# A linear-attention and feed-forward block: one attention tile product per head instead of two, with q copied through DRAM

### What does this kernel compute?

```python
def cosformer(x, Wq, bq, Wk, bk, Wv, bv, Wo, bo):      # 16 heads of 16 columns
    q, k = relu(x @ Wq.T + bq), relu(x @ Wk.T + bk)    # split into heads
    v = x @ Wv.T + bv
    q_ = concat([q * sin, q * cos], -1)                # sin, cos of the position, 32 columns
    k_ = concat([k * sin, k * cos], -1)
    kv = einsum('nld,nlm->ndm', k_, v)
    z = 1 / maximum(einsum('nld,nd->nl', q_, k_.sum(1)), 1e-4)
    return merge_heads(einsum('nld,ndm->nlm', q_, kv) * z[:, :, None]) @ Wo.T + bo

def ffn(x, k0, k1, k2, s0, s1, s2):                    # k0, k1, k2 boolean: weights +1 and -1
    h = relu(s0 * (concat([x, -x], -1) @ sign(k0))) * 2    # 512 -> 1024
    h = relu(s1 * (h @ sign(k1))) * 2                      # 1024 -> 1024
    return s2 * (h @ sign(k2))                             # 1024 -> 256

x = x + layernorm(cosformer(layernorm(x), ...))        # x: 2 batches of 4096 rows of 256
x = x + layernorm(ffn(layernorm(x), ...))
```

### What was edited?

One tile of 32 by 32 now serves one head: its 32 rows are the sin and the cos half of one head's q, and its 32 columns are 16 columns of numerators and 16 equal columns of denominators. So sin and cos need no second product, and numerators and denominators come out of one: 16 instructions instead of 32. For that each head's 16 rows of q must stand twice among the partitions; q is stored twice to a DRAM tensor and loaded back as `q_dup`. The four PSUM banks then hold numerators and denominators in mixed half tiles. ScalarE copies the even ones out under a mask (`keep_even`), VectorE merges the odd ones in and folds the denominators of four banks into one tile (`merge`, `even_den`), takes one reciprocal of it, and spreads it by two shuffles. The rows of Wo are permuted to match. The matrices of the heads (`hm`) are built by copies, a shuffle and masked adds.

Beside this, x of chunk 1 is loaded early into a second buffer (`fo`), with its own transposed halves; the first chunk's q weights have a semaphore of their own, and the last k/v tile of chunk 0 comes after the transposes of chunk 1. The sums of chunk 8 stand ahead of the feed-forward of chunk 0, and ScalarE takes k/v of chunk 10 ahead of other work.

```diff
-    rows = np.tile(by.transpose(1, 0, 3, 2).reshape(NB, 2 * CH), (B, 1))
+    row = np.tile(by.transpose(1, 0, 3, 2).reshape(NB, 2, 1, CH), (B, 1, HD, 1)).reshape(NCH, PW, CH)
+    rows = np.tile(row, (1, P // PW, 1))
     cols = np.ascontiguousarray(by.transpose(2, 1, 3, 0)).reshape(P, NB * T * 2)
     ident = np.eye(P, dtype=np.float32)
-    r, c = np.arange(P)[:, None] % PW, np.arange(PW)[None, :]
-    mask = (r // HD == c // HD).astype(np.float32)
+    r = np.arange(P) % PW
+    mask = np.stack([r // 8 == n for n in range(4)] + [r < HD, r >= HD], axis=1).astype(np.float32)
...
+def merged_rows():
+    k, c, r = np.meshgrid(np.arange(KE), np.arange(P // PW), np.arange(PW), indexing="ij")
+    turn = np.where(r < HD, k, KE + k)
+    return (k * P + (c - turn) % (P // PW) * PW + r).reshape(-1)
...
-        q_all = sb("q_all", [P, KE, L])
+        q_st = sb("q_st", [P, KE, CH])
+        q_dup = sb("q_dup", [P, 2, KE, CH])
...
+        hm = sb("hm", [P, 2, KE, PW])
+        ssb = sb("ssb", [P, KE, 2, 3 * HD])
+        ssw = sb("ssw", [P, KE, 2, 3 * HD])
...
+        num_e = sb("num_e", [P, KE, CH])
+        den = sb("den", [P, CH])
+        rec = sb("rec", [P, KE, CH])
...
+        q_rows = nc.dram_tensor("q_rows", [NCH, 2 * P, KE * CH], F32, kind="Internal").ap()
...
+        x_1 = fo
...
+        def halves(a):
+            return (att_hi, att_lo) if isinstance(a, int) and a == 1 else (xt_hi, xt_lo)
...
             def load_rows(c):
-                src = rows_d[bass.ds(c, 1), :].to_broadcast([P, 2 * CH])
+                src = pick(rows_d, c)
                 after(sp, s_qs, c * KE)
                 after(sp, s_qc, c * KE)
-                sp.dma_start(pos_rows[:].rearrange("p s c -> p (s c)"), src).then_inc(s_rows, 16)
+                sp.dma_start(pos_rows[:], src).then_inc(s_rows, 16)
+                rows_c = pick(q_rows, c).rearrange("(g e r) f -> e g r f", e=2, r=PW)
+                sp.wait_ge(s_qst, c * 32 + 32)
+                for e in range(2):
+                    sp.dma_start(q_dup[:, e].rearrange("p k c -> p (k c)"), rows_c[e]).then_inc(s_qd, 16)
+            def store_q(a):
+                rows_a = pick(q_rows, a).rearrange("(m t r) f -> t m r f", t=2, r=HD)
+                sp.wait_ge(s_q, a * KE + KE)
+                for t in range(2):
+                    sp.dma_start(rows_a[t], q_st[:].rearrange("p k c -> p (k c)")).then_inc(s_qst, 16)
...
-            sp.dma_start(wq_f, wq_t.rearrange("(k p) f -> p k f", p=P)).then_inc(s_first, 16)
+            sp.dma_start(wq_f, wq_t.rearrange("(k p) f -> p k f", p=P)).then_inc(s_wqf, 16)
+            sp.dma_start(bq_col[:], bq.rearrange("(k p) -> p k", p=P), allow_slow_non_contiguous=True).then_inc(s_wqf, 16)
+            sp.dma_start(x_1[:].rearrange("p t e -> p (t e)"), x_c[1]).then_inc(s_xa, 16)
...
             load_x(2)
+            store_q(0)
             load_rows(0)
             load_xr(0)
             for a in range(3, 6):
                 load_x(a)
+                store_q(a - 2)
...
-            def attend(c, dens=wp):
-                for s in range(2):
-                    for d in range(4):
-                        head, bank_d = ((kvn, yp[0]), (kvn, yp[1]), (kvd, dens[0]), (kvd, dens[1]))[d]
-                        h = d % 2
-                        for i in range(P // PW):
-                            rows, cols = i * PW, (i + d) % (P // PW) * PW
-                            last = nc.tensor.matmul(
-                                bank_d[cols:cols + PW, :], head[rows:rows + PW, h, s, :],
-                                qsc[side(c)][rows:rows + PW, s, h, :], start=s == 0, stop=s == 1,
-                                tile_position=(rows, cols))
+            def attend(c, odd=wp):
+                for d, bank_d in enumerate((yp[0], yp[1], odd[0], odd[1])):
+                    for i in range(P // PW):
+                        rows, cols = i * PW, (i + d) % (P // PW) * PW
+                        last = nc.tensor.matmul(
+                            bank_d[cols:cols + PW, :], hm[rows:rows + PW, d // 2, d % 2, :],
+                            qsc[side(c)][rows:rows + PW, d // 2, d % 2, :], start=True, stop=True,
+                            tile_position=(rows, cols))
                 last.then_inc(s_atp, 1)
...
+            pe.wait_ge(s_xtl, 1)
+            project_kv(0, 0, wide, lambda: pe.wait_ge(s_xtl, KE))
+            project_kv(0, 1, wide)
+            pe.wait_ge(s_wlo, 2)
+            project_q(0)
+            project_kv(0, 2, wide)
+            pe.wait_ge(s_q, KE)
+            transpose_x(1)
+            project_kv(0, 3, wide)
+            project(1)
...
-            pe.wait_ge(s_kvt, 1 * 3)
+            pe.wait_ge(s_kvt, 2)
...
             pe.wait_ge(s_ob, KE)
             project_kv(NB + 1, 2, late, direct=1)
             project_kv(NB + 1, 3, late, direct=1)
-            pe.wait_ge(s_den, 8)
+            pe.wait_ge(s_nm, 4)
             project_q(NB + 1, acc)
             pe.wait_ge(s_kv, NB * T + 2)
             transpose_x2(0)
+            pe.wait_ge(s_q, (NB + 2) * KE)
+            open_acc()
+            sums(NB)
             pe.wait_ge(s_ffw, 6)
             pe.wait_ge(s_x2l, KE)
             pe.wait_ge(s_kv, NB * T + T)
             for n in range(8):
                 hidden(0, n, w0, x2_hi, x2_lo, KE)
             layer1(0, 0)
-            pe.wait_ge(s_q, (NB + 2) * KE)
-            open_acc()
-            sums(NB)
             layer1(0, 1)
-            pe.wait_ge(s_att, 2 * KE)
+            pe.wait_ge(s_den, 2 * G)
             scaled(2)
             attend(2)
             layer1(0, 2)
-            pe.wait_ge(s_den, 12)
+            pe.wait_ge(s_nm, 6)
             project_o(1)
             layer1(0, 3)
...
-                pe.wait_ge(s_den, c * G + 2 * G)
+                pe.wait_ge(s_nm, c * KE + 2 * KE)
                 project_kv(a, 0, wp, direct=2)
...
                 layer1(f, 7)
-                pe.wait_ge(s_att, c * KE + 2 * KE)
+                pe.wait_ge(s_den, c * G + 2 * G)
                 layer2(f, 0)
...
+            def keep_even(c):
+                act.wait_ge(s_atp, c + 1)
+                for k in range(KE):
+                    nc.scalar.activation(num_e[:, k, :], yp[k][:], ACT.Copy, scale=low_half).then_inc(s_ne, 1)
...
+            def keep_q(a, banks=wp):
                 for h in range(KE):
                     act.wait_ge(s_qp, a * KE + h + 1)
-                    nc.scalar.activation(q_all[:, h, bass.ds(pos * CH, CH)], banks[h][:], ACT.Relu,
-                                         bias=bq_col[:, h:h + 1]).then_inc(s_q, 1)
+                    if h == 0:
+                        after(act, s_qst, a * 32)
+                    nc.scalar.activation(q_st[:, h, :], banks[h][:], ACT.Relu, bias=bq_col[:, h:h + 1]).then_inc(s_q, 1)
...
+            act.wait_ge(s_wqf, 32)
+            nc.scalar.activation(wq_hi[:], wq_f, ACT.Copy).then_inc(s_whi, 1)
+            std(ln_a, 1)
+            norm_x(1, x_1)
+            keep_q(0)
+            split_x(1)
...
                 norm(ln_o, c, ob, ob, s_on)
+                keep_even(c + 1)
                 hidden(f, 10)
-                split_att(c + 1, 0)
                 scale_v(a, 0, pos, 2)
                 scale_v(a, 1, pos, 2)
                 hidden(f, 11)
                 std(ln_2, c)
                 norm(ln_2, c, ob, x1n, s_xn2)
                 scale_v(a, 2, pos, 2)
-                split_att(c + 1, 1)
                 hidden(f, 12)
                 scale_v(a, 3, pos, 2)
                 hidden(f, 13)
...
                     std(ln_a, a + 1)
                     norm_x(a + 1)
                 hidden(f, 14)
-                keep_q(a, pos)
+                keep_q(a)
                 hidden(f, 15)
                 if not last:
                     split_x(a + 1)
+                split_att(c + 1, 0)
+                split_att(c + 1, 1)
                 ff_end(f)
...
                 after(dve, s_atp, b * NB)
                 for h in range(KE):
                     sums = acc[h][:, 0:2 * VW].rearrange("p (s c) -> p s c", s=2)
-                    nc.vector.tensor_copy(k_sum[:, h, :, :], sums[:, :, PW:VW]).then_inc(s_sum, 1)
-                    nc.vector.tensor_tensor(kvn[:, h, :, :], sums[:, :, 0:PW],
-                                            mask[:].rearrange("p (o c) -> p o c", o=1).to_broadcast([P, 2, PW]),
-                                            ALU.mult).then_inc(s_kvt, 1)
-                dve.wait_ge(s_sum, (b + 1) * KE)
-                nc.vector.tensor_tensor(kvd[:].rearrange("p h s c -> p (h s) c"),
-                                        mask[:].rearrange("p (o c) -> p o c", o=1).to_broadcast([P, 2 * KE, PW]),
-                                        k_sum[:].rearrange("p h s o -> p (h s) o").to_broadcast([P, 2 * KE, PW]),
-                                        ALU.mult).then_inc(s_kvt, 1)
-            def q_cos(c, pos):
+                    heads = ssb[:, h].rearrange("p s (u c) -> p s u c", c=HD)
```

(208 more changed lines are left out.)

129 lines of the change are left out of this document (63 added, 66 removed).

### Where does the old version spend its time?

How to read it: one execution, slowest core, us unless ns; L and a number is a source line. 1 busy time by engine, 2 the same in 40 slices (tenths; PEclk the granted TensorE clock), 3 DMA queues, 4 the chain that set the end, 5 groups by cost and what they waited for, 6 DMA issues and landing times.

```text
span 968.5 us, 18322 instructions
## 1 busy us (share of the span) xinstructions
PE 951.6 (98%) x6901; PEld 564.3 (58%) x6901; DVE 654.8 (68%) x1418; ACT 424.0 (44%) x844; POOL 101.1 (10%) x126
## 2 busy tenths in 40 slices
PE   8999999899999999999999999999999999999997
PEld 5878655565656556565564646464655555555544
DVE  6897888659576694847658585858585858575333
ACT  4677554534435454344434343433334343434232
POOL 1110111002020100202002020202010111101000
PEclk9999999999999999999999999999999999999999
DMA  7121111120212102121110212121212121111010
GB/s 232 62 65 55 55 44 46 66 44 1 89 22 87 22 0 87 22 65 22 47 42 21 68 28 59 35 52 41 46 43 43 43 43 43 22 44 22 1 22 22
DMA packets 16868, 45.29 MB, mean 47 GB/s; under 512 B 3521, under 2 KB 6337, under 8 KB 16833
## 3 DMA queue, kind: packets, MB, share of 16 engines
q1 hardware_dynamic: 14672, 36.95, 11.7%
q0 software_dynamic: 2160, 7.87, 5.2%
HBM read 28.56 MB, written 16.25 MB: 46 GB/s over the span
## 4 chain that ended last, share of the span: by engine, by line
PE 93%; DVE 3%; ACT 2%; DMA 1%; issue 0%; POOL 0%; ACTq 0%; SPq 0%; DVEq 0%; POOLq 0%
PE ffp L366 39%; PE wp L366 17%; PE acc L366 15%; PE yp L366 13%; PE yp L450 3%; PE acc L419 2%; PE wp L470 1%; PE wp L384 1%; DMA xa<-x 1%; DVE att L1097 1%; PE wp L450 1%; ACT ob L735 0%; DVE ln_a_stats L980 0%; ACT v_f L761 0%; DVE ln_stats L980 0%
## 5 line engine op out<-in xcount | busy, mean ns | idle before, releaser
L366 PE MATMUL ffp<-h_hi,w 128*128 128x512 f16 x704 | 267.3, 380 | 0.0
L366 PE MATMUL ffp<-h_lo,w 128*128 128x512 f16 x704 | 266.8, 379 | 0.0
L975 DVE SCALAR_TENSOR_TENSOR h_lo<-ffp,h_hi 128x512 f16<-128x512 f32 x152 | 103.2, 683 | 169.9 <-ACT h_hi L786 169.9
L786 ACT ACTIVATE h_hi<-ffp 128x512 f16<-128x512 f32 x152 | 90.3, 594 | 188.8 <-PE ffp L366 188.0
L366 PE MATMUL acc<-h_hi,w 128*128 128x512 f16 x320 | 121.4, 379 | 0.0
L366 PE MATMUL acc<-h_lo,w 128*128 128x512 f16 x320 | 121.3, 379 | 0.0
L366 PEld LDWEIGHTS ffp<-h_hi,w 128*128 128x128 f16 x704 | 68.8, 98 | 89.0 <-issue 6.2
L366 PEld LDWEIGHTS ffp<-h_lo,w 128*128 128x128 f16 x704 | 69.0, 98 | 77.1
L366 PE MATMUL yp<-w,h_hi 128*128 128x256 f16 x496 | 110.3, 273 | 0.0
L366 PE MATMUL yp<-w,h_lo 128*128 128x256 f16 x496 | 110.2, 273 | 0.0
L1097 DVE RECIPROCAL att<-att 128x512 f32<-128x512 f32 x32 | 107.2, 3351 | 0.4
(11 more groups left out here) (208 smaller groups left out, 1671.5 us busy)
## 6 DMA issues: line engine op xcount, KB each, us to landing
pos_rows<-pos_rows_in SPq DMA_DIRECT2D x16, 512.0 KB, 4.5
x1n<-x SPq DMA_DIRECT2D x16, 512.0 KB, 3.3
xa<-x SPq DMA_DIRECT2D x15, 512.0 KB, 3.3
out<-x1n SPq DMA_DIRECT2D x15, 512.0 KB, 5.1
out<-fo POOLq DMA_DIRECT2D x15, 512.0 KB, 5.3
h_hi<-k SPq DMA_DIRECT2D x2, 512.0 KB, 9.2
xa<-x SPq DMA_DIRECT2D x2, 256.0 KB, 2.9
qsc<-wkv_t SPq DMA_DIRECT2D x1, 512.0 KB, 4.7
```

The lines of the kernel that those rows point to most:

```text
L366: return nc.tensor.matmul(dst, lhs, rhs, start=start, stop=stop)
L786: nc.scalar.activation(dst, hidden_bank(n, second)[:], ACT.Relu).then_inc(s_hh, 1)
L975: return nc.vector.scalar_tensor_tensor(out=dst, in0=src, scalar=scalar, in1=hi, op0=sign_op, op1=ALU.subtract)
```

### How long did it take before?

| | |
|---|---|
| median of 3 runs | 972.57 us (970.32 to 972.67) |
| profiled execution, its own time and its span | 970.52 us, span 968.5 us |
| TensorE products busy (PE) | 951.6 us, 98% of the span |
| VectorE (DVE), ScalarE (ACT), GpSimd (POOL) busy | 654.8, 424.0, 101.1 us |
| chain that ended last, share of TensorE | 93% |
| DMA | 45.29 MB, mean 47 GB/s |
| reciprocal of a 128x512 tile on VectorE | x32, 107.2 us together |
| qsc tiles times kvn or kvd (attention) | 1,024 product records of 32x32 weights and 512 columns |

### What did the forecast say?

The prediction took TensorE to bound the kernel: 972.6 us, less 18 for halved products and 3 at the start, plus 4 for new waits, gives 955.6, stated as 955 us with a range of 948 to 963.

### Did it help?

Change in run time: +0.68%.

The changed kernel takes 978.59 us (median of four runs, 976.95 to 979.44) against 972.48 us before (median of four runs now). The ratio is 1.0068 with a 95% interval of 1.0053 to 1.0084: slower by 6.1 us, where 955 us was forecast. The profiled execution took 979.44 us, with a span of 977.8 us. It is the longest of its four runs, and the profiled one of before is 2 us under its median, so the two traces lie 9.3 us apart (977.8 and 968.5 us) and the medians 6.1 us.

What follows compares the result with a forecast made beforehand.

Steps and rivals of the forecast that it cites:

- TensorE sets the time.: Whole kernel: TensorE busy 951.6 of 968.5 us, VectorE only 654.8, so the number of products counts.
- Halved products: 1.1 us a chunk, 18 us in all.: Attention blocks: halving the products of a 2.37 us block saves 1.1 us a chunk, 18 us over 16 chunks.
- The start: 3 us back.: First 25 us: of 5 us lost to idling and slower clock, 3 return with chunk 1's x in its own buffer.
- The merge's wait for ScalarE's copies: Six mixed chunks: the merge waits for masked copies behind the attention output's norm, about 0.4 us each, 2 us together.
- Early on the load of x of chunk 3 stands behind the round trip of q: Early chunks: this load behind q's DRAM round trip, plus the heads' matrices' longer chain at first hand-over, costs 2 us.
- The strongest way to the other side: All 16 chunks: q's round trip and copies cost TensorE 1.4 us each, slower clock behind; 976 us; slower given 4%.
- The sum.: Whole kernel: 972.6 less 18 and 3, plus 4 of new waits, gives 955.6 us; stated as 955.

### Why was the prediction wrong?

The forecast was 955 us, with 948 to 963 as its range; the changed kernel took 978.6 us against 972.5 before.

**The main cause.** The doubled q comes back from DRAM in loads whose outermost dimension is 4. The traces point to four of the 16 DMA engines for them: the DMA share falls to 0.25, at 104 GB/s, while an x load stands behind them in the same queue, and each such load has 4 packets beyond its 128 rows of data, where one of the same bytes as 128 consecutive rows has 16. So x of chunk 3 landed 17.8 us after its issue, and x of chunk 6 14.8 us after, where 3.3 was the median before. TensorE idled 14.06 and 7.50 us. Behind each gap it ran at the granted clock of 0.50 for a while, and the way to the next chunk's transposes took 11.96 instead of 10.71 us and 13.27 instead of 10.72: 3.8 us more. With 1.1 us for the matrices of the heads, this is nearly all of the 26.8 us that were lost between chunk 2 and the first attention block; 13.2 us were won back after it. With nothing changed but the order of q's columns, so that the same bytes are loaded as 128 consecutive rows, the kernel took 961.9 us, 16.7 us less, and was faster than before (ratio 0.9898). Two such narrow loads at each of the two places, added alone to the kernel before, made it slower by 6.1 us (977.9 against 971.8), and the same bytes in the wide shape left it at 971.9. That the changed kernel is slower by 6.1 us too is chance: there the narrow shape cost 16.7 us and the savings stood against it.

A page of the Trainium skill has the rule: "DMA: Bandwidth & Descriptors", in the section on why a DMA increments its semaphore by 16, says that a DMA is spread over the largest number of engines, up to 16, that divides the slowest dimension of both its accesses. By that rule the loads of the doubled q get four engines and its stores, whose outermost dimension in DRAM is 8, eight. The trace agrees: the share stands at 0.25 with 104 GB/s at the end of such a stretch, and at 0.50 with 203 while stores are outstanding too. The same page, in its section on queues, rings and completion order, says that each engine consumes the descriptors of a ring in order, so an x load that uses all 16 is complete only once its parts on the four busy ones are. The trace agrees here too: x took 14.8 to 17.8 us when it was issued right behind the narrow loads, in both orders of the list that were run, and 9.06 us when 10.2 us lay between.

**Point by point.**

- *"TensorE sets the time."* It did in the loops, where it is busy for 100.0 of 100 us in most stretches. In the projections of the first batch it stopped being so: 6.85 us busy of the 20 between 40 and 60 us, against 19.78 before.
- *Halved products: 1.1 us a chunk, 18 us in all.* The block went from 2.37 to 1.16 us. Tried alone, with half the products left out of the kernel before, it gave 14.1 us, and its trace has new waits at the hand-overs. The mechanism was right, the sum 4 us too large for that kernel. From the first attention block to the end the kernel before takes 866.5 us, the changed one 853.3, and the changed one with the doubled q loaded as 128 consecutive rows and with ScalarE's masked copies ahead of the norm 848.5: there 18.0 us are gained.
- *The start: 3 us back.* Chunk 2's transposes start at 28.37 instead of 32.64 us, so 4.3 us came. All of it and more was gone by chunk 3.
- *The merge's wait for ScalarE's copies: 0.4 us in six chunks, 2 us in all.* The waits sum to 5.2 us, 0.69 in five chunks and 1.73 in one. With the copies put ahead of the norm of the attention output, on top of the loads of 128 consecutive rows, the kernel took 954.5 us, and a mixed chunk, whose feed-forward layers carry attention and projections between them, got shorter by 0.98 us. It takes 58.49 us before and 58.27 in the changed kernel, so of the 1.2 us that the halved products save 1.0 was lost again. Over five chunks that is 4.9 us, with the wait of 1.73 about 6.6: right in kind, but the forecast was under a third of it.
- *"Early on the load of x of chunk 3 stands behind the round trip of q"*: together with the heads' matrices, 2 us. **This is the step that failed.** The chunk and the queue were named, but no row stood behind the price, the number of engines was not asked for, and the second place, chunk 6, was not seen. The heads' matrices account for a wait of 2.03 us, where 0.85 stood before; the queue for 21.6 us of waiting and 3.8 us at the slow clock behind it. Together with them 26.8 us were lost where 2 were forecast.
- *The strongest way to the other side, 976 us by 1.4 us in each of 16 chunks.* The time came near it by another way: two long gaps in the projections, and in the later chunks no wait over 1.73 us. That the two numbers lie close is chance.
- *The sum.* With the terms as measured, 19.4 us saved in 16 blocks, 4.3 us in the start, 6.6 us lost at the merge and 26.8 us ahead of the first attention block, the estimate is 9.7 us slower; the two spans differ by 9.3.

### What carries over to other kernels?

When a change adds transfers to a queue, look at the outermost dimension of both accesses, not only at the bytes: a DMA share that stands at a quarter or a half while loads are outstanding is a sign that few engines work, and a load behind them in the queue pays. Reordering the columns of a weight on the host made such a load one of 128 consecutive rows, with no added work on the chip (961.9 us instead of 978.6). Moving it to another place of the queue does not repair it when the next urgent load is only some 11 us away: that moved the wait from chunks 3 and 6 to chunks 4 and 7 and left the time at 977.7 us.

### What did the runs show that was not expected?

- A DMA share of 0.25 went with 104 GB/s and one of 0.50 with 203, about 26 GB/s for each engine that this share stands for. A 512 KB load of x landed in 3.3 us in the median of the kernel before and in 17.8 us when 1 MB of narrow loads and 768 KB of others stood ahead of it.
- After the idle 14.06 us the granted clock was 0.50, and it was still 0.50 from 54 to 56 us, after TensorE had taken up work at 53.14: the eight transposes took 1.97 us instead of 1.03. In the stretch from 40 to 60 us the mean clock was 0.66.
- A wait of 0.69 us on TensorE in a loop was worth 0.98 us a round when it went; why more than the wait is open.
